# VectorE's node stage written out step by step in a two-layer graph network kernel

### What does this kernel compute?

```python
h = jnp.maximum(_layernorm(x, axis=-1), 0.0)
...
def _rgcn_layer(h, basis, comp, loop_w, bias, src, dst, etypes, enorm):
    hsrc = h[src]
    coef = comp[etypes]
    msg = jnp.zeros_like(hsrc)
    for b in range(basis.shape[0]):
        msg = msg + coef[:, b:b + 1] * (hsrc @ basis[b])
    msg = msg * enorm
    agg = jax.ops.segment_sum(msg, dst, num_segments=h.shape[0])
    return agg + bias + h @ loop_w
...
h = h_init
h = relu(_rgcn_layer(h, basis1, comp1, loop_w1, bias1, src, dst, etypes, enorm))
h = relu(_rgcn_layer(h, basis2, comp2, loop_w2, bias2, src, dst, etypes, enorm))
h = h + h_init
mu = h.mean(-1, keepdims=True)
var = ((h - mu) ** 2).mean(-1, keepdims=True)
return x + (h - mu) * rsqrt(var + 1e-5) * ln_g + ln_b
```

### What does the change do?

```diff
-            node_loop(dve, nodes_c)
+            for it in range(-1, NQ // TA + 2):
+                nodes_c(it)
```

### What does the profiler show before the change?

The page is one execution under the profiler, slowest core; times in us unless marked ns, Lnnn a source line. Parts: engine busy times, 40 slices in busy tenths (PEclk is TensorE's granted clock), DMA queues, the critical chain, the costliest instruction groups (busy, mean ns, idle before and its releaser), DMA issues.

```text
span 2418.9 us, 50665 instructions
## 1 busy us (share of the span) xinstructions
PE 2316.9 (96%) x13720; PEld 2029.9 (84%) x13720; DVE 1934.0 (80%) x5816; ACT 1151.4 (48%) x2664; POOL 1222.8 (51%) x999
## 2 busy tenths in 40 slices
PE   5999989999999979999999999989999999999996
PEld 4888777888888868888888888879999999999996
DVE  4777767777777767777777777769999999999997
ACT  3333333333333322222222222228888888888786
POOL 3224555444444323333333333336877777777787
PEclk9999999999999989999999999999999999999998
DMA  9996776677533333333333334336877777777784
GB/s 345 410 401 180 210 205 200 210 222 241 153 86 72 74 85 87 87 87 86 83 83 81 83 87 139 87 101 235 282 256 269 261 262 264 259 266 259 265 281 144
DMA packets 178172, 452.66 MB, mean 187 GB/s; under 512 B 23850, under 2 KB 82762, under 8 KB 178054
## 3 DMA queue, kind: packets, MB, share of 16 engines
q1 hardware_dynamic: 134470, 396.21, 47.1%
q0 software_dynamic: 40864, 52.68, 12.2%
q10 hardware_dynamic: 2720, 2.62, 0.3%
HBM read 259.02 MB, written 192.42 MB: 187 GB/s over the span
## 4 chain that ended last, share of the span: by engine, by line
PE 63%; DVE 22%; issue 10%; POOL 2%; DMA 2%; SPq 1%; DVEq 1%; ACT 0%; POOLq 0%; ACTq 0%
PE psM L620 54%; DVE cst L1146 6%; DVE dst_row L1124 5%; DVE psM L1115 4%; PE psT L594 3%; PE psT L569 3%; DVE dst_row L1131 2%; DVE psS L1157 2%; PE psS L583 1%; PE psS L581 1%; POOL agg L487 1%; DVE loA L883 1%; DVE loB L883 1%; DMA dst_row<-in_dst_dram 1%; DVE cnr L1137 1%
## 5 line engine op out<-in xcount | busy, mean ns | idle before, releaser
L986 DVE SCALAR_TENSOR_TENSOR xg<-psM,cw,xg 128x256 f32<-128x256 f32 x1568 | 684.6, 478 | 352.9 <-PE psM L620 352.5
L620 PE MATMUL psM<-basis_hi,hiA 128*128 128x512 f32 x1960 | 796.6, 406 | 25.5 <-DVE loA L883 25.5
L620 PE MATMUL psM<-basis_hi,loA 128*128 128x512 f32 x1960 | 778.9, 397 | 0.0
L620 PE MATMUL psM<-basis_lo,hiA 128*128 128x512 f32 x1960 | 775.7, 396 | 0.0
L487 POOL DMA_INDIRECT agg<-magg,sidx x156 | 248.3, 1592 | 717.8 <-ACT magg L767 477.9
L620 PEld LDWEIGHTS psM<-basis_hi,hiA 128*128 128x128 f32 x1960 | 370.5, 189 | 96.9 <-issue 25.2
L620 PEld LDWEIGHTS psM<-basis_hi,loA 128*128 128x128 f32 x1960 | 370.6, 189 | 89.1
L620 PEld LDWEIGHTS psM<-basis_lo,hiA 128*128 128x128 f32 x1960 | 372.7, 190 | 67.7
L736 ACT ACTIVATE xg<-psM,cw 128x256 f32<-128x256 f32 x392 | 164.7, 471 | 368.9 <-DVE xg L1096 225.3
L544 POOL TENSOR_TENSOR xg<-dst_row,xg 128x512 f32<-128x512 f32 x196 | 253.1, 1292 | 165.3 <-DVE dst_row L1131 165.1
L664 PE MATMUL psM<-hiA,loop_hi 128*128 128x256 f32 x784 | 240.9, 307 | 21.0 <-issue 21.0
(11 more groups left out here) (100 smaller groups left out, 4291.9 us busy)
## 6 DMA issues: line engine op xcount, KB each, us to landing
xg<-in_x_dram SPq DMA_DIRECT2D x196, 512.0 KB, 5.5
agg<-agg_init SPq DMA_DIRECT2D x194, 512.0 KB
basis_raw<-agg SPq DMA_DIRECT2D x98, 512.0 KB, 6.6
dst_row<-agg SPq DMA_DIRECT2D x98, 512.0 KB, 4.2
out_dram<-xg SPq DMA_DIRECT2D x97, 512.0 KB, 4.8
pre_e<-xg SPq DMA_DIRECT2D x98, 128.0 KB, 4.0
xg<-pre_e SPq DMA_DIRECT2D x98, 128.0 KB, 2.8
dst_row<-in_dst_dram SPq DMA_DIRECT2D x10, 625.0 KB, 12.1
```

Of the source, the lines that this page charges most:

```text
L620: last = pe.matmul(psM[b][:], h[:, k % 2, kh * P:(kh + 1) * P], w[:, kh, b * W2:(b + 1) * W2], start=(n == 0), stop=(n == 3 * KH - 1))
L986: dve.scalar_tensor_tensor(out=acc[:, s, j], in0=psM[b][:, j * D:(j + 1) * D], scalar=cw[:, s, n + 2:n + 3], in1=acc[:, s, j], op0=ALU.mul ...
```

### What were the times without the change?

| | before |
|---|---|
| time, median of 3 runs | 2420.01 us (2419.51 to 2420.33) |
| profiled execution: its own time, and its span | 2421.01 us, 2418.9 us |
| mean granted clock of TensorE | 0.985 |
| TensorE busy | 2316.9 us (96%) |
| VectorE busy | 1934.0 us (80%) |
| ScalarE busy | 1151.4 us (48%) |
| GpSimd busy | 1222.8 us (51%) |
| DMA, mean over the span | 187 GB/s |

### What was expected?

It took VectorE and TensorE, both nearly full in the node stage, as the bound: 2420.0 - 9 x 3.7 = 2387 us, with a small gain from cheaper waits 2386 us; range 2378 to 2399 us in 8 cases of 10.

### Did it help?

Change in run time: -1.4%.

| | before | after |
|---|---|---|
| time, median | 2419.76 us (2417.37 to 2420.33, 4 runs) | 2384.6 us (2383.73 to 2386.77, 4 runs) |
| ratio to before | | 0.9863 (95% interval 0.985 to 0.9876) |
| span of the profiled execution | 2418.9 us | 2383.1 us |
| TensorE busy | 2316.9 us (96%) | 2304.2 us (97%) |
| VectorE busy | 1934.0 us (80%) | 1933.4 us (81%) |

A forecast was written before the change was run, and what follows sets the result against it.

The forecast's parts named there:

- The sum, 9 stalls of 3.7 us off 2420 us: VectorE's node-stage loop: removing nine jumps back of 3.7 us each takes 2420.0 us to 2387 us.
- That VectorE's stall is worth its whole length, not the 2.2 us for which TensorE stood idle (2400 us): Node stage: each jump removed gains VectorE's 3.70 us; if TensorE's 2.21 us set the pace, 20 us gained, 2400 us.
- A small gain from waits with constants: VectorE's waits in the node stage: counts become constants, bringing at most a few us; 2387 becomes 2386 us.
- That the cost is "the jump": VectorE's node-stage loop: the jump back itself leaves VectorE idle 3.70 us before a step's first instruction, 32.9 us in all.
- That the other engines' jumps were hidden: Node-stage loops of the other engines: their jumps back cost no time, being hidden before and after the change.
- That straight code might be fetched too slowly (2427 us): VectorE's straight node stage: slow fetch beside row traffic stretches 160 steps by 0.25 us, 40 us; any slower outcome 0.05.

### Why was the prediction right, and where its reason was incomplete?

**The main cause.** VectorE, the pacing engine of the node stage, stood still 3.5 to 3.8 us at each of nine jumps back, because its sequencer had to fetch the loop's first instructions again. Between branch and next instruction 3.7 us passed, five 8 KB packets of code came a trip, two of them starting inside the stall, and 32.9 us of idle time in all stood ahead of the first instruction of a step. The straight program has no such jump and none of these stalls. The kernel went from 2419.76 to 2384.6 us. The same loop moved by 63 instructions, with no other change to the stage, also lost the stalls: 60.1 us a trip in place of 63.8, which over nine jumps is 33 us.

**The sum, 9 stalls of 3.7 us off 2420 us: right.** It gave 2387 us, with a small gain on top 2386 us. 35.2 us were gained. In the profiled executions (spans of 2418.9 and 2383.1 us) VectorE's first instruction of the stage already starts 1.4 us earlier (1637.26 and 1635.89 us), ahead of all jumps; the other 34.4 us of the 35.8 us between the spans come from the stage. So the stage gave 1.1 us more than the 33.3 forecast; the 1.4 us ahead of it have no known cause and are less than the spread of the kernel before from run to run (2417.37 to 2420.33 us).

**That VectorE's stall is worth its whole length, not the 2.2 us for which TensorE stood idle (2400 us): right.** From 1700 to 2300 us of the kernel before, VectorE waited for another engine only once, for 0.4 us, so nothing but its own work and the jumps held it up. The 2.2 us were also not all that TensorE lost at a stall: its transposes start 7.77 us apart at one (1756.46 and 1764.23 us) and 7.02 us at the next (1820.24 and 1827.26 us), 4.0 and 3.3 us more than in other steps. TensorE runs behind a stall at 3.73 us a step where it has no gap (transposes at 1764.23, 1767.97, 1771.70 us in the kernel before), and VectorE at 3.75 us (60.1 / 16). TensorE has almost no slack, but VectorE is a hair slower, so VectorE sets the end. By these two figures (an estimate) the straight kernel can gain at most 0.02 us a step more from a faster VectorE before TensorE binds.

**A small gain from waits with constants: not there.** A loop of 8 steps keeps the register arithmetic in 160 steps and took 2384.42 us, the straight program 2384.6 us. 3.75 us a step stand in both.

**That the cost is "the jump": incomplete.** With 19 jumps in place of 9, of a body of 141 slots, the kernel was as fast as with none. In the kernel before, the jumps of TensorE's weight loads, ScalarE and GpSimd took 0.2 to 0.3 us. What costs is a target no longer held. With 32 steps a trip, 540 slots, four stalls of 3.5 us gave 2399.58 us.

**That the other engines' jumps were hidden: the outcome was right, the reason not.** They took 0.2 to 0.3 us and were short, not hidden. When ScalarE's body was made 473 slots long, its jump took 4.2 us and the kernel 2395.99 us, 11.4 us more than the changed kernel: a long one would not have been hidden.

**That straight code might be fetched too slowly (2427 us): it isn't here.** 13 packets in 400 us, one each 31 us, came while the other DMA work kept the engines 0.81 busy, and VectorE was 99% busy. The Trainium skill, "Runtime: NRT & Kernel Launch", section on instruction fetch mechanics, says that straight code is prefetched in sequence and that a "taken branch whose target isn't in the current 2-page window forces a DMA fetch of the target page before execution can continue". The traces agree with both: straight code came in evenly spaced packets with VectorE 99% busy, and the slow jump had two packets and 3.7 us ahead of its target. They don't agree with its size of a page (next paragraph).

**What is held: shown by position, not by a register of the chip.** Semaphore increments that nobody waits for were put ahead of the node stage to move the loop in VectorE's program. The body of 274 slots stalled with shifts of 0, 15 and 143 instructions (trips of 63.8, 65.2 and 65.1 us), and not with 63, 127, 255 and 511 (60.1 us). A period of 128 and a limit at the fourth block touched explain all seven. The shifts alone would fit a period of 32 or 64 too, but the straight program's packets came 31 us apart with some 128 instructions of VectorE between two of them. Two more rows fit the edges so placed: with a shift of 15 VectorE stood still for another 1.85 us after two instructions of the body, and in the kernel before, the branch itself came 0.4 us late. That the fourth block is too many because one more is fetched ahead of it is an inference; five packets a trip for four blocks fit it. The same section of the Trainium skill gives 32 KiB to an engine like VectorE, in blocks of 16 KiB (256 instructions). Four blocks of 8 KB have the same sum, but the packets of 8 KB speak for the smaller block. With blocks of 256, no single stretch of positions holds the shifts that stalled (0, 15, 143) without one of those that didn't (63, 127, 255). The measurement decides.

### What carries over to other kernels?

Look at the idle time that the profile calls "issue" at the pacing engine's loop, and at the time between the branch and the next instruction: 0.2 to 0.3 us was a short jump here, 3.2 to 4.4 us a refetch, and packets of the instruction queue in a loop's steady state confirm it. The cure is a shorter body as well as a straight program: 8 steps in place of 16 gave the whole gain here. By the rule above, a body of VectorE of at most 257 instructions (1 + 2 x 128) can't touch a fourth block, wherever it lies; this limit is worked out and not tested, and the longest body without a stall in any of these kernels, apart from the 274 that lay well, was ScalarE's of 240. A body near the limit can stall or not by where it lies, so a few instructions added far ahead of a loop can move a kernel by over 1% (2388.07 us with 64 useless increments, 2440.41 us with 144); suspect that when an edit elsewhere has an effect it can't have.

### What was not expected of the hardware?

- The phase of a loop against blocks of 128 instructions decides over 3.7 to 5.1 us a trip: trips of 60.1, 63.8 and 65.2 us for identical work. The kernel before lay, if the limit is the fourth block of 128 touched, one instruction over it.
- A loop can fetch more code than straight code: 30 packets against 13 in the same 400 us, and none in the loop that lies well.
- The stall doesn't grow with the body: 3.7 us with 274 slots, 3.5 us with 540.
- TensorE's granted clock was 0.97 to 0.98 in the six 100 us windows from 1700 to 2300 us of the kernel before, and 1.00 in the same windows after. 1.00 is the level of 2.4 GHz; a mean of 0.98 is that level with a short part at 1.2 GHz. TensorE had stood idle for some 2.5 us in each trip before (22.9 us at the nine jumps from 1700 to 2300 us, ahead of L664 and L689). What the slow part cost was not measured by itself, but VectorE, which set the pace, waited for no one but for those 0.4 us.
